# Layers 3 and 4 of a four-layer network: batches side by side on quarters of TensorE's columns in place of tiles by expert

## What was changed

Layer 3 mixes a 128x128 weight for each of the 32 batches on TensorE: in four of layer 2's steps, eight matmuls with 9 rows (eight conditions and the identity, so that the residual is in the weight), 32 columns of stationary data and 512 of moving data write the quarters of two PSUM banks. ScalarE and VectorE copy them out, SyncE writes them to DRAM and reads them back with the batches turned into the free axis. Then four batches at a time go side by side, each to one quarter of the output's partitions (TensorE's columns), with its own weights: 32 tokens stationary, the weights moving. The activations are turned on TensorE where that needs it. Layer 4 sorts nothing: SyncE loads each batch's 384 KB of weights (32 loads in place of 14) and each batch's biases, repeated for 32 partitions, in 32 more. The loads of batches 0 to 15 reuse the place of the mixing operands, those of batches 16 to 31 the place of layer 2's expert weights. The output is sent in eight parts. The tables of layer 4's tiles fall away.

```diff
+K2 = E + 1
+QW = D * D // GB
+CH = QW // 512
 LATE = 2 * C1 - 1
+MIX = 1
...
+        arena = sb("arena", [P, B // 2 * W3])
+        lm, mask, planes = arena[:, 0:QW], arena[:, QW:2 * QW], arena[:, 2 * QW:]
+        late_w3 = exw[:].rearrange("p e n -> p (e n)")
+        wmix = sb("wmix", [P, B, P])
+        b3 = sb("b3", [P, NG, WB3])
+        def w3(b, lo, n):
+            home, at = (arena, b) if b < B // 2 else (late_w3, b - B // 2)
+            return home[:, at * W3 + lo:at * W3 + lo + n]
...
+        x3n, x3t = xg, hs
+        ug = [wt[u][:, 0:2 * I3] for u in range(2)]
+        sl = [wt[u][:, 2 * I3:3 * I3] for u in range(2)]
+        h3 = [wt[u][:, 3 * I3:4 * I3] for u in range(2)]
+        ht = [wt[u][:, 4 * I3:5 * I3] for u in range(2)]
+        x4 = [wt[u][:, 5 * I3 + P:6 * I3] for u in range(2)]
...
-            sp.dma_start(l2w[:], l2w_d).then_inc(in_l2, 16)
             sp.dma_start(shw[:], shared_d).then_inc(in_sh, 16)
+            sp.wait_ge(arena_set, 2)
+            for r in range(GB):
+                sp.dma_start(lm[r * S:r * S + K2, :], l2w_d[r]).then_inc(in_l2, 16)
+                sp.dma_start(mask[r * S:r * S + K2, :], mask_d[r]).then_inc(in_l2, 16)
...
+            for n in range(GB):
+                sp.wait_ge(plane_ready, 2 * (n + 1))
+                for rr in range(2):
+                    r, half = n // 2 * 2 + rr, n % 2
+                    plane = planes[:, (2 * n + rr) * 512:(2 * n + rr + 1) * 512]
+                    t = r * S + half * (S // 2)
+                    sp.dma_start(mix_d[:, t:t + S // 2, :].rearrange("b (j t) o -> j b (t o)", j=GB), plane
+                                 ).then_inc(mix_out, 16)
+                if n % 2:
+                    sp.wait_ge(mix_out, 16 * 2 * (n + 1))
+                    for r in range(n - 1, n + 1):
+                        rows = slice(r * S, (r + 1) * S)
+                        sp.dma_start(wmix[rows, :, :], mix_d[:, rows, :].rearrange("b t o -> t b o")).then_inc(in_mix, 16)
+            regs = registers(sp, "expert3", B // 2)
+            def load_biases(half, e):
+                for n in range(B // 2):
+                    b = half * (B // 2) + n
+                    sp.dma_start(b3[b % GB * S:(b % GB + 1) * S, b // GB, :],
+                                 l3b_d[ds(e[n], 1)].rearrange("o p n -> p (o n)")).then_inc(in_b3, 16)
+            def load_weights(half, e):
+                for n in range(B // 2):
+                    b = half * (B // 2) + n
+                    sp.dma_start(w3(b, 0, W3), l3w_d[ds(e[n], 1)].rearrange("o p n -> p (o n)")
+                                 ).then_inc(in_w3[b // GB], 16)
+            def experts3(half):
+                return load(sp, regs, tab_3[0:1, half * (B // 2):(half + 1) * (B // 2)], EXPERT[0:1] * (B // 2))
+            sp.wait_ge(tab3_ready, 1)
+            sp.wait_ge(mix_done, 2 * GB)
+            sp.wait_ge(in_mix, 16 * GB)
+            e = experts3(0)
+            load_weights(0, e)
+            load_biases(0, e)
+            e = experts3(1)
+            load_biases(1, e)
             for u in range(2):
-                sp.wait_ge(y3_spread[u], GB * LAST3)
-            sp.wait_ge(y3_added, 2 * GB)
-            sp.dma_start(out_d, x4[:, 0:T]).then_inc(out_sent, 16)
-            sp.wait_ge(out_sent, 16)
+                sp.wait_ge(wg_ready[u], N1 // 2)
+                sp.wait_ge(wu_ready[u], N1 // 2)
+                sp.wait_ge(wd_ready[u], N1 // 2)
+            load_weights(1, e)
+            for q in range(NG):
+                sp.wait_ge(x4_ready, q + 1)
+                sp.dma_start(out_d[q * P:(q + 1) * P, :], x4[q % 2]).then_inc(out_sent[q % 2], 16)
...
+            pool.wait_ge(in_l2, 16 * 2 * GB)
+            for c in range(CH):
+                cols = slice(c * 512, (c + 1) * 512)
+                nc.gpsimd.tensor_tensor(lm[:, cols], lm[:, cols], mask[:, cols], ALU.mult).then_inc(masked, 1)
...
+            pool.wait_ge(in_b3, 16 * B)
+            for q in range(NG):
+                pool.wait_ge(x3n_ready, q + 1)
+                nc.gpsimd.tensor_tensor(b3[:, q, 2 * I3:], x3n[q % 2][:], b3[:, q, 2 * I3:], ALU.add).then_inc(x3b_ready, 1)
...
-            def scale_terms(lo, hi):
-                for n in range(lo, hi):
-                    b, g = n // E, n % E
-                    if b >= 2 and g == 0:
-                        act.wait_ge(wsum_ready, b - 1)
-                    nc.scalar.activation(terms[b % 2][:, g, :], mw[:, g, :], ACT.Copy,
-                                         scale=sm("cond_bc")[:, g * B + b:g * B + b + 1]).then_inc(terms_ready, 1)
...
+                if MIX <= i < MIX + GB:
+                    n = i - MIX
+                    act.wait_ge(mix_done, 2 * n + 2)
+                    nc.scalar.copy(planes[:, 2 * n * 512:(2 * n + 1) * 512], pm[0][:]).then_inc(plane_ready, 1)
...
+            def turn(q):
+                act.wait_ge(x3t_done, q + 1)
+                nc.scalar.copy(x3t[:, q * P:(q + 1) * P], pm[q % 2][:, P:2 * P]).then_inc(x3t_ready, 1)
+            def silu(q):
+                act.wait_ge(ug_ready, q + 1)
+                past(act, h3_ready, max(q - 1, 0))
+                nc.scalar.activation(sl[q % 2], ug[q % 2][:, 0:I3], ACT.Silu).then_inc(silu_ready, 1)
+            def turn_hidden(q):
+                act.wait_ge(ht_done, q + 1)
+                past(act, y3_done, max(q - 1, 0))
+                nc.scalar.copy(ht[q % 2], pu[q % 2][:, 0:I3]).then_inc(ht_ready, 1)
+            turn(0)
+            for q in range(NG):
+                if q + 1 < NG:
+                    turn(q + 1)
+                if q:
+                    turn_hidden(q - 1)
+                silu(q)
+            turn_hidden(NG - 1)
...
+            V.tensor_copy(tab_3[:], pm[0][0:1, FIRST:FIRST + B]).then_inc(tab3_ready, 1)
...
-            link(V.tensor_tensor(wpick[:], eq[:, 0:S1, :], wd[:].unsqueeze(1).broadcast_to([B, S1, E]), ALU.mult))
-            V.tensor_reduce(wrow[:], wpick[:], AX, ALU.add).then_inc(wrow_ready, 1)
...
+                if MIX <= i < MIX + GB:
+                    n = i - MIX
+                    dve.wait_ge(mix_done, 2 * n + 2)
+                    V.tensor_copy(planes[:, (2 * n + 1) * 512:(2 * n + 2) * 512], pm[1][:]).then_inc(plane_ready, 1)
...
+            def keep_x3(q):
+                dve.wait_ge(x3_done, q + 1)
+                if q >= 2:
+                    dve.wait_ge(x3t_done, q - 1)
+                    dve.wait_ge(x3b_ready, q - 1)
+                V.tensor_tensor(x3n[q % 2][:], pm[q % 2][:, 0:P], b_mix, ALU.add).then_inc(x3n_ready, 1)
+            def add_bias3(q):
+                dve.wait_ge(ug_done, q + 1)
+                past(dve, h3_ready, max(q - 1, 0))
+                V.tensor_tensor(ug[q % 2], pg[q % 2][:], b3[:, q, 0:2 * I3], ALU.add).then_inc(ug_ready, 1)
+            def mult3(q):
+                dve.wait_ge(silu_ready, q + 1)
+                past(dve, ht_done, max(q - 1, 0))
+                V.tensor_tensor(h3[q % 2], sl[q % 2], ug[q % 2][:, I3:], ALU.mult).then_inc(h3_ready, 1)
+            def finish3(q):
+                dve.wait_ge(y3_done, q + 1)
+                dve.wait_ge(x3b_ready, q + 1)
+                if q >= 2:
+                    dve.wait_ge(out_sent[q % 2], 16 * (q // 2))
+                V.tensor_tensor(x4[q % 2], py[q % 2][:, 0:P], b3[:, q, 2 * I3:], ALU.add).then_inc(x4_ready, 1)
+            dve.wait_ge(in_wide, 16)
+            keep_x3(0)
             dve.wait_ge(sh_gelu, LATE + 1)
             dve.wait_ge(sh_u, LATE + 1)
-            dve.wait_ge(y_done[0], N1 // 2)
             V.tensor_tensor(hb[0][:], pu[0][:], gl[0][:], ALU.mult).then_inc(sh_h, 1)
-            def scale_part(q):
-                lo, hi = PARTS[q:q + 2]
...
+            keep_x3(1)
+            dve.wait_ge(sh_d, LATE + 1)
+            V.tensor_tensor(x2[:, HT:T], pg[1][:], x2[:, HT:T], ALU.add).then_inc(x2_ready, 1)
+            dve.wait_ge(in_b3, 16 * B)
+            for q in range(NG):
+                add_bias3(q)
+                if q + 2 < NG:
+                    keep_x3(q + 2)
+                if q >= 2:
+                    finish3(q - 2)
+                mult3(q)
+            finish3(NG - 2)
+            finish3(NG - 1)
...
+            def mix(n):
+                if n == 0:
+                    pe.wait_ge(in_small, 16)
+                    pe.wait_ge(masked, CH)
+                    pe.wait_ge(tabs_ready, TABLES)
+                    pe.wait_ge(wslot_ready, 1)
+                else:
+                    pe.wait_ge(plane_ready, 2 * n)
+                for j in range(GB):
+                    for rr in range(2):
+                        r, half = n // 2 * 2 + rr, n % 2
+                        rows = slice(r * S, r * S + K2)
+                        last = mm(pm[rr][j * B:(j + 1) * B, :], sm("cond_mix")[rows, :],
+                                  lm[rows, (half * GB + j) * 512:(half * GB + j + 1) * 512], start=True, stop=True)
+                        if j == GB - 1:
```

(192 more changed lines are left out.)

252 lines of the change are left out of this document (49 added, 203 removed).

## The computation

```python
x = x + lora_layer(x, cond_8, ...)                       # layer 1
x = x + moe_top2_plus_shared(x, cond_8, ...)             # layer 2: 2 of 8 experts per batch, I = 512
# layer 3: a weight mixed for each batch
masked_w = weight * mask[None, :, :]                     # 8 x 128 x 128
w_bot = jnp.einsum('bg,got->bot', y, masked_w)
x = x + jnp.einsum('bnt,bot->bno', x, w_bot) + bias
# layer 4: one expert of 8 for each batch, H = 256
expert = jnp.argmax(opcode_onehot, axis=-1)
up = jnp.einsum('bsd,bhd->bsh', x, W_up[expert]) + b_up[expert][:, None, :]
gate = jnp.einsum('bsd,bhd->bsh', x, W_gate[expert]) + b_gate[expert][:, None, :]
hidden = jax.nn.silu(up) * gate
x = x + jnp.einsum('bsh,bdh->bsd', hidden, W_down[expert]) + b_down[expert][:, None, :]
```

## Where the time went without the edit

| | |
|---|---|
| time, median of 3 runs (lowest to highest) | 135.75 us (135.36 to 137.31) |
| the profiled execution's own time | 135.39 us |
| its span in the trace | 133.6 us |
| mean granted TensorE clock | 0.992 |
| PE, DVE, ACT, POOL busy share | 93%, 70%, 58%, 30% |
| moved by DMA | 14.86 MB |

### Profiler output for the unedited kernel

How to read it: one execution, slowest core, us unless ns; L and a number is a source line. 1 busy time by engine, 2 the same in 40 slices (tenths; PEclk the granted TensorE clock), 3 DMA queues, 4 the chain that set the end, 5 groups by cost and what they waited for, 6 DMA issues and landing times.

```text
span 133.6 us, 3288 instructions
## 1 busy us (share of the span) xinstructions
PE 123.7 (93%) x830; PEld 100.8 (75%) x830; DVE 93.6 (70%) x277; ACT 77.8 (58%) x208; POOL 40.1 (30%) x161
## 2 busy tenths in 40 slices
PE   6999989999699999999999999999999979999940
PEld 5343424336599999999999999998676669999930
DVE  1675999979967776767575867665799647485860
ACT  3519988785637666776676666751600035687760
POOL 4003799259903112311132113200000037730000
PEclk9999999999999999999999999999999999999996
DMA  4999999138999910000000000000000000000003
GB/s 125 308 379 421 429 423 416 74 89 270 300 315 337 315 47 2 0 0 7 0 0 0 7 2 0 0 0 5 2 0 0 0 0 7 0 2 0 0 2 159
DMA packets 4098, 14.86 MB, mean 111 GB/s; under 512 B 464, under 2 KB 624, under 8 KB 4080
## 3 DMA queue, kind: packets, MB, share of 16 engines
q1 hardware_dynamic: 4080, 14.66, 30.0%
HBM read 14.13 MB, written 0.52 MB: 110 GB/s over the span
## 4 chain that ended last, share of the span: by engine, by line
PE 78%; DVE 10%; DMA 3%; issue 2%; DVEq 1%; ACT 1%; SPq 1%; ACTq 0%
PE py L847 15%; PE pu L838 13%; PE pg L832 13%; PE py L897 5%; PE pg L913 5%; PE pu L913 4%; PE py L922 4%; PE pm L897 3%; DMA lead_sb<-lead_dram 3%; PE pg L801 3%; PE pu L804 3%; PE py L811 2%; DVE wt L615 2%; DVE hb L554 2%; PE py L792 1%
## 5 line engine op out<-in xcount | busy, mean ns | idle before, releaser
L378 ACT COPY wt<-expert_sb 128x512 f32 x44 | 26.9, 617 | 16.5 <-PE pu L838 9.0
L311 POOL COPY xg<-x 128x32 f32 x88 | 14.4, 209 | 41.6 <-PE pu L838 37.8
L847 PE MATMUL py<-hb,wt 128*128 128x128 f32 x176 | 23.4, 276 | 0.4 <-DVE hb L622 0.4
L832 PE MATMUL pg<-xg,wt 128*128 128x128 f32 x176 | 23.3, 275 | 0.2 <-DVE wt L615 0.2
L838 PE MATMUL pu<-xg,wt 128*128 128x128 f32 x176 | 23.3, 275 | 0.0
L622 DVE TENSOR_TENSOR hb<-pu,gl 128x512 f32<-128x512 f32 x22 | 15.1, 692 | 10.2 <-PE pu L838 9.8
L832 PEld LDWEIGHTS pg<-xg,wt 128*128 128x128 f32 x176 | 21.4, 192 | 1.0 <-issue 1.0
L847 PEld LDWEIGHTS py<-hb,wt 128*128 128x128 f32 x176 | 21.4, 192 | 0.7 <-DVE hb L622 0.6
L637 DVE SCALAR_TENSOR_TENSOR x<-py,wslot,x 128x32 f32 x88 | 16.1, 244 | 8.1 <-PE py L847 8.0
L838 PEld LDWEIGHTS pu<-xg,wt 128*128 128x128 f32 x176 | 21.4, 192 | 0.0
L358 ACT ACTIVATE terms<-mw,small_sb 128x128 f32<-128x128 f32 x48 | 14.9, 390 | 3.7 <-DVE mw L541 3.1
(11 more groups left out here) (111 smaller groups left out, 145.5 us busy)
## 6 DMA issues: line engine op xcount, KB each, us to landing
expert_sb<-expert_dram SPq DMA_DIRECT2D x8, 768.0 KB, 12.4
l3w_sb<-l3w_dram SPq DMA_DIRECT2D x14, 386.5 KB, 4.1
shared_sb<-shared_dram SPq DMA_DIRECT2D x1, 768.0 KB, 7.0
l2w_sb<-l2w_dram SPq DMA_DIRECT2D x1, 576.0 KB, 5.4
out_dram<-x SPq DMA_DIRECT2D x1, 512.0 KB, 2.9
lead_sb<-lead_dram SPq DMA_DIRECT2D x1, 384.0 KB, 4.1
lead_sb<-lead_dram SPq DMA_DIRECT2D x1, 320.0 KB, 3.0
small_sb<-small_dram SPq DMA_DIRECT2D x1, 145.0 KB, 4.4
```

The source lines that it names most:

```text
L311: nc.gpsimd.tensor_copy(xg[u][:, j * S:(j + 1) * S], x1[:, ds(offs[u * GB + j], S)]).then_inc(xg_ready[u], 1)
L378: return nc.scalar.copy(wt[u][:, lo:lo + I1], exw[:, ds(e, 1), lo:lo + I1].rearrange("p o n -> p (o n)"))
L832: last = mm(pg[u][:, c * TT:(c + 1) * TT], wt[u][:, c * P:(c + 1) * P], xg[u][:], start=True, stop=True)
L847: last = mm(py[u][:, 0:TT], wt[u][:, 2 * I1 + c * P:2 * I1 + (c + 1) * P], hb[u][:, c * TT:(c + 1) * TT], start=(c == 0), stop=(c == C1 - 1))
```

## A guess before measuring

TensorE was taken to bound the kernel, with loads second. 135.4 us plus 15.5 for mixing plus 3 less 2.3 for shorter tables gave about 151 us, lowered to 148 since turns may be cheaper; range 128 to 160.

## Measured

New time over old: 1.234, so slower.

The changed kernel takes 168.16 us (median of 4 runs, 166.91 to 168.85) against 135.92 us before: a ratio of 1.234, 95% interval 1.222 to 1.247. It is slower by 32 us. The profiled execution spans 165.7 us.

What follows compares the result with a forecast made beforehand.

Steps and rivals of the forecast that it cites:

- 3 us behind them: Layers 3 and 4 after layer 2's steps: 34 us for eight groups plus 8 us fill and drain, against 39 us before.
- four quarters overlap only by one record: TensorE's small matmuls: only one matmul's second record overlaps the next's first, so n matmuls take n + 1 records' time, not 2n.
- its rival at 0.35: All four TensorE quarters stream together: mixing 8 us, a group 2.5 us, whole kernel 130 us; chance 0.35.
- The call of slower: Whole kernel: slower than before given 0.6, faster 0.3, same 0.1.
- the weight loads start near 83 us and end near 130 us, before TensorE does: Layer 4's loads, second to TensorE: 32 weight loads take 37 us, biases about 10 us, starting once mixed weights are back.
- shorter tables give back 2.3 us: Shorter tables and an earlier wpick were to save 2.3 us.
- mixing costs 15.5 us inside layer 2's steps: Layer 3's mixing matmuls on TensorE in layer 2's already full steps: 4 x 9 records of 0.43 us, 15.5 us.

## Looking back

### Why the prediction was wrong in its size, and right in its direction by luck

It forecast 148 us, 128 to 160, and slower at 0.6. The time is 168.16 us against 135.92 us before: slower, and outside the range. Of its sum, 15.5 us within layer 2's steps (the stage in which the mixing runs) measured 10.4 us; 3 us behind them measured 11.2 us; and 2.3 us saved ahead of them measured 10.5 us lost. The overlap of TensorE's quarters was priced too low, the waits for loads and for GpSimd much too low.

**Main cause.** The change makes layer 4's weight loads wait for layer 3's mixed weights, and the mixing itself is late and costly. The loads, issued from 28 to 44 us before, were issued from 105 to 143 us, most of them when there was little else to do: layer 2's steps ended at 113.5 us, and TensorE was busy only 1.6 of the 17.6 us up to 136.6 us. With the biases loaded first the kernel took 157.8 us; with the round trip of the mixed weights left out as well 141.1 us; with all of the mixing left out 121.3 us, under the kernel before. So of the 46.8 us between 168.2 and 121.3 us, taken away in this order, 10.4 hang on the bias loads' place in the queue, 16.7 on the round trip, and 19.7 on the rest of the mixing, whose end the weights waited for until then. By stage, between the traces of the first and the last of these kernels, 24.4 us lie behind the steps, 12.6 in them and 9.3 ahead of them.

**The step that four quarters overlap only by one record.** This carried most of the forecast slowdown, and it is wrong. An f32 matmul shows as two records. The step assumed that records start in order with the two records of a matmul next to each other, so that four matmuls take five records' time: 2.15 us for layer 4's up and gate products, 4.3 us for a group of four batches, 15.5 us for the four mixings. Measured were 1.06 us, 2.42 us, and 4 x 1.09 us. The trace shows four of the eight records running together and the other four from 0.45 us later. With all four matmuls on one quarter they took 3.62 us, and the kernel without mixing took 20.7 us more, so the overlap comes from giving each matmul its own quarter and not from the 32 stationary columns. The Trainium skill, TensorEngine Tiling (Array Packing), section Key Properties, says that different tiles run weight loads and matmuls in parallel; this case agrees, in f32 too, with 3.62 / 1.07 = 3.4 times on four quarters. The prediction had this as its rival at 0.35 and gave it 130 us, and 2.5 us for a group; the group was right, and the 130 us was missed through the loads and through GpSimd's work. The call of slower was right by luck: with the measured overlap in it, an estimate from these numbers, the prediction's own sum comes to about 126 us, which is faster than before.

**The step that the weight loads start near 83 us and end near 130 us, before TensorE does.** This was called second, and it was what bound. Their length came out right in total (an estimated 47 us; issues and landings took from 105 to about 150 us), but not in its terms: the two halves of the weights took 9.8 and 9.2 us of issues where 37 us had been given, and the biases 18 us where 10 had. The start was 22 us too early: the last mixed weights were only sent off at 86.6 us, and they came back at 103.3 us, after 9.3 us for the writes and 7.0 us for the reads. The wait was also taken to end with the last load. But the biases were issued between the two halves of the weights, and no group could go past its bias sum until the last of them had landed: VectorE waited 17.9 us, and TensorE's clock dropped to its 1.2 GHz level meanwhile (0.50 granted from 130 to 140 us), so that the group after it took 1.94 us for up and gate instead of 1.06.

**The step that shorter tables give back 2.3 us.** The part ahead of layer 2's steps became 10.5 us longer (31.2 to 41.7 us). The prediction gave no cost to the mixing operands' loads and GpSimd's work on them. They came to 7 us of clearing, a wait of 21.9 us and 10.2 us of products ahead of the first gather of tokens in GpSimd's order, and TensorE stood 6.1 us waiting for that gather. With all mixing left out the steps started at 32.4 us, 9.3 us earlier; some 3 us of that are an earlier end of layer 2's shared part, whose cause was not told apart. The shorter tables gave nothing back that can be seen.

**The step that mixing costs 15.5 us inside layer 2's steps.** The steps grew by 10.4 us, of which TensorE's 4 x 1.09 us are less than half. ScalarE waits about 3 us for each mixing, copies 0.6 us and loads registers for 0.7 to 1.9 us before the next gelu; TensorE then waits for the activations that come of it, 1.7 us at the second mixing.

**What the prediction did not have.** The output is sent in eight parts. The first part, issued behind 16 weight loads, took 10.4 us, and two places for such parts were too few. Eight places took the changed kernel to 162.3 us, 5.9 us less.

**Where it ends.** With the biases first and eight places the kernel takes 152.4 us, and each of the last four groups waits for its four weight loads, 3.86 us for 1.57 MB. Beyond that only an earlier start or fewer bytes can help: 32 loads by batch move 12.6 MB where 14 by tile moved 5.5 MB, and nothing of the 12.6 MB is under way before the mixed weights are back.

### What to carry to other kernels

When a change makes the matmuls cheap by giving each small piece its own weights, cost the transfers first: when may the first start, what stands ahead of it in the queue, and what waits for the last. Place loads that depend on nothing (here the biases) ahead of everything that waits, and give the output enough places that it need not overtake the loads. A helper engine's new work costs what it delays in that engine's own order, here a gather behind 10 us of products and a gelu behind a copy, and not what it costs on the engine that looks busiest.

### What the runs showed of the hardware

- Four f32 matmuls of 32 stationary and 512 moving columns on the four column quarters take 1.06 us, and eight of them with 9 rows, on two row groups and four column quarters, 1.09 us. One f32 matmul of 128 stationary and 512 moving columns takes 0.86 us. The Trainium skill, TensorE: Matmul & The Clock Gate, Part 3, gives 2.38 times for three column tiles of 512 columns. The 3.4 times measured here for four, in f32, lie in line with it (0.85 of the number of tiles against 0.79).
- Eight loads to nine partitions each, 1.2 MB in all, were all there only 20 us after the last of them was issued. In that time the DMA engines were busy at a share of 0.95 and moved 99 GB/s in all. The 768 KB expert loads behind them landed 27.5 us after their issue (median), against 11.9 us in the kernel without mixing. Loads of 384 KB over 128 partitions ran at 408 GB/s. What limits the narrow ones, their nine partitions or the form of their rows, was not told apart.
- A register load of ScalarE took 0.7 us in the mixing steps with the round trip left out, and up to 1.9 us in the changed kernel and 4.0 us in the one with the biases first. In these steps it grew only behind writes of the mixed weights to DRAM: beside the bias loads, in two mixing steps of the kernel with the biases first, it stayed at 0.7 us. That these writes are the cause is likely; no run varied them alone.
- SyncE issued 16 loads of 384 KB in 9.2 to 9.8 us, 0.57 to 0.61 us each, and 32 loads of 80 KB in 18 us, 0.56 us each: small loads cost it as much as large ones.
